# Late retention tiles in an order of their own per engine, three gate products in the drain, gating by groups, table loads ahead

### Which function is being tuned?

```
x = x + xattn(layernorm(x), ctx)          # softmax(ex @ eother^T) @ ctx
n = layernorm(x)
q, k, v = heads(n @ Wq + bq), heads(n @ Wk + bk), heads(n @ Wv + bv)
q, k = rotary_xpos(q, k)
scores = einsum('bhqd,bhkd->bhqk', q, k) * decay_mask
ret = einsum('bhqk,bhkd->bhqd', scores, v)
ret = (ret - mean) / sqrt(var + 1e-5) * gn_w + gn_b       # over (rows, d) of a head
x = x + (silu(n @ Wg + bg) * concat(ret)) @ Wo + bo
x = x + ffn(layernorm(x))                 # logits, softmax, top 2, capacity 256, 8 experts of 512-2048-512
```

### Which lines change?

The late tiles leave the slot scheme. Each engine gets a written order of its own: while tile i is masked and split, tile i + 1 is projected, rotated and turned. Of the four gate products of the second batch, one stays ahead of tile 4's scores; two stand around the last tile's scores and one behind its values, and their banks change. Scaling, gating and splitting go group by group, and an output product waits for a group and not for all four. The transposes of the second layer norm for tiles 0 to 3 move behind tile 7's values, the logits of these tiles behind the second output product. A square root and an exponential on data that nothing needs are put ahead of the real ones, so that their tables are loaded then. The early tiles start at unit 73, 9 units apart, instead of 70 and 10, and the guest work ahead of them moves by one to three units.

```diff
-    FIRST, PERIOD = 70, 10
-    LATE = 8
+    FIRST, PERIOD = 73, 9
     STEPS = 17
-    LATE_SLOTS = LATE * (LT - 1) + STEPS
...
-    MOE_BANKS = ((tp[2], tp[6]), (tp[2], tp[6], tp[7]))
+    MOE_BANKS = ((tp[0], tp[1]), (tp[0], tp[1], tp[4]))
     SMALL = bank[6]
     BANKS = ((2, 3, 6, 7), (0, 1, 4, 5))
-    HEAD_BANK = (2, 7)
-    OUT_BANK = (2, 3, 6, 7, 0, 1, 4, 5)
+    HEAD_BANK = (2, 4)
+    GATE_BANK = (2, 3, 6, 7, 4, 2, 6, 7)
+    OUT_BANK = (2, 3, 6, 7, 2, 6, 7, 5)
...
@@ ScalarE
-            def gates(b):
-
-                if b == 0:
-                    act.wait_ge(sem["bg_in"], 16)
-                    act.wait_ge(sem["s_lo"], GH * QT)
-                else:
-                    act.wait_ge(sem["av"], UNITS)
-                for g in range(GROUPS):
-                    i = b * GROUPS + g
+            def gates(*tiles):
+
+                for i in tiles:
+                    b, g = i // GROUPS, i % GROUPS
+                    if i == 0:
+                        act.wait_ge(sem["bg_in"], 16)
+                        act.wait_ge(sem["s_lo"], GH * QT)
+                    if i == GROUPS:
+                        act.wait_ge(sem["av"], UNITS)
                     act.wait_ge(sem["gate_psum"], i + 1)
-                    act.activation(gate[b][:, g, :], bank[BANKS[b][g]][:, :], ACT.Silu,
+                    act.activation(gate[b][:, g, :], bank[GATE_BANK[i]][:, :], ACT.Silu,
                                    bias=bg[:, g:g + 1], scale=1 / W_SCALE).then_inc(sem["gate"], 1)
...
+            high(LT, "q")
+            kn_high(LT)
+            v_high(LT)
+            high(LT, "k")
+            gates(LT)
+            for i in range(LT, TILES):
+                s_high(i, 0)
+                s_high(i, 2)
+                if i + 1 < TILES:
+                    high(i + 1, "q")
+                    if (i + 1) % QT < LAST:
+                        kn_high(i + 1)
+                    v_high(i + 1)
+                    high(i + 1, "k")
+                    result(i)
+                    state_high(i)
+            gates(5, 6)
+            result(TILES - 1)
+            gates(7)
+            act.activation(hrstd, all_ones[:, 0:GROUPS], ACT.Sqrt).then_inc(sem["ahead"], 1)
+            for i in (0, 1):
+                norm_high(act, s, MOE_BANKS[0], moe, i, i)
             head_root(1)
-            group_scale(1)
-            gated_high(1, range(GROUPS))
+            group_scale(1, (0, 1))
+            gated_high(1, (0,))
+            group_scale(1, (2,))
+            gated_high(1, (1,))
+            group_scale(1, (3,))
+            gated_high(1, (2, 3))
...
@@ VectorE
                 dve.wait_ge(sem["hstd"], b + 1)
+                wait(dve, sem["ahead"], b)
                 link(dve.reciprocal(hrstd, hstd))
...
+            rotate(LT, "q")
             norm_low(dve, s, RET_BANKS[1], sem, 7, TILES + 7)
+            rotate(LT, "k")
             norm_mean(dve, s, moe, batch_tiles(0), 0)
-            for m in range(LATE_SLOTS):
-                late(m, step)
-                if m == 7:
-                    norm_rstd(dve, s, moe, batch_tiles(0), 0)
-                    for i in batch_tiles(0):
-                        norm_apply(dve, s, moe, i, 0)
-                if m == 34:
-                    for i in (0, 1):
-                        norm_low(dve, s, MOE_BANKS[0], moe, i, i)
+            low(LT, "q")
+            kn_low(LT)
+            v_low(LT)
+            low(LT, "k")
+            for i in range(LT, TILES):
+                more = i + 1 < TILES
+                mask(i, 0)
+                mask(i, 2)
+                s_low(i, 0)
+                if more:
+                    rotate(i + 1, "q")
+                s_low(i, 2)
+                if more:
+                    grow(i)
+                    rotate(i + 1, "k")
+                    low(i + 1, "q")
+                    if (i + 1) % QT < LAST:
+                        kn_low(i + 1)
+                    v_low(i + 1)
+                    decay(i)
+                    low(i + 1, "k")
+                    tile_stats(i)
+                    state_low(i)
+            norm_rstd(dve, s, moe, batch_tiles(0), 0)
+            for i in (0, 1):
+                norm_apply(dve, s, moe, i, 0)
+            tile_stats(TILES - 1)
             head_sums(1)
             for i in (2, 3):
+                norm_apply(dve, s, moe, i, 0)
+            head_variance(1)
+            for i in (0, 1):
                 norm_low(dve, s, MOE_BANKS[0], moe, i, i)
-            head_variance(1)
             group_norm(1)
-            gated(1, range(GROUPS))
-            gated_lower(1, range(GROUPS))
+            gated(1, (0, 1))
+            gated_lower(1, (0,))
+            gated(1, (2,))
+            gated_lower(1, (1,))
+            gated(1, (3,))
+            gated_lower(1, (2, 3))
+            for i in (2, 3):
+                norm_low(dve, s, MOE_BANKS[0], moe, i, i)
...
@@ TensorE
                 elif i == LT + 1:
-                    pe.wait_ge(sem["gate"], LT + n + 1)
+                    pe.wait_ge(sem["xt_lo"], 2 * TILES)
+                    if h == "v":
+                        pe.wait_ge(sem["gate"], LT + 1)
                 else:
                     pe.wait_ge(sem["masked"], GH * b + n + 1)
                 if i == 0:
@@ -1349,11 +1400,15 @@
                     pe.wait_ge(sem["masked"], GH * QT)
                     if g == 3:
                         pe.wait_ge(sem["ret"], QT)
-                else:
+                elif g == 0:
                     pe.wait_ge(sem["xt_lo"], 2 * TILES)
                     pe.wait_ge(sem["acc"], UNITS)
+                else:
+                    pe.wait_ge(sem["masked"], GH * (TILES - 1))
+                    if g == 3:
+                        pe.wait_ge(sem["ret"], TILES - 1)
                 for k in range(KD):
-                    last = three(pe, bank[BANKS[b][g]][:, :], w_hi[:, 3, k, g * P:(g + 1) * P],
+                    last = three(pe, bank[GATE_BANK[i]][:, :], w_hi[:, 3, k, g * P:(g + 1) * P],
                                  w_lo[:, 3, k, g * P:(g + 1) * P], xt_hi[:, k, b * SEQ:(b + 1) * SEQ],
...
             def out(i):
                 b, c = i // QT, i % QT
-                pe.wait_ge(sem["g_lo"], (b + 1) * GROUPS)
                 if b == 0:
                     pe.wait_ge(sem["gate"], QT)
                     pe.wait_ge(sem["means"], 1)
                 else:
-                    pe.wait_ge(sem["masked"], GH * TILES)
+                    pe.wait_ge(sem["gate"], TILES)
                     pe.wait_ge(sem["ret"], TILES)
                 for g in range(GROUPS):
+                    if c == 0:
+                        pe.wait_ge(sem["g_lo"], b * GROUPS + g + 1)
...
-            for m in range(LATE_SLOTS):
-                late(m, step)
-                if m in (0, 1):
-                    norm_turn(pe, s, RET_BANKS[1], sem, 6 + m, TILES + 6 + m)
-                if 3 <= m < 7:
-                    gates(LT + m - 3)
-                if m == 31:
-                    pe.wait_ge(sem["masked"], GH * (TILES - 1))
-                    moe_turns(0, 0, 1)
-                if m == 35:
-                    moe_turns(0, 2, 3)
-                    pe.wait_ge(sem["gw_lo"], 1)
-                    logits(0, 1, 2, 3)
+            project(LT, "q")
+            norm_turn(pe, s, RET_BANKS[1], sem, 6, TILES + 6)
+            project(LT, "k")
+            norm_turn(pe, s, RET_BANKS[1], sem, 7, TILES + 7)
+            turn(LT, "q")
+            project(LT, "v")
+            turn(LT, "k")
+            gates(LT)
+            for i in range(LT, TILES):
+                scores(i)
+                if i + 1 < TILES:
+                    project(i + 1, "q")
+                    project(i + 1, "k")
+                    growth(i)
+                    turn(i + 1, "q")
+                    project(i + 1, "v")
+                    turn(i + 1, "k")
+                    values(i)
+            gates(5)
+            gates(6)
+            values(TILES - 1)
+            gates(7)
+            pe.wait_ge(sem["masked"], GH * TILES)
+            moe_turns(0, 0, 1)
             head_means(1)
+            moe_turns(0, 2, 3)
             out(4)
             out(5)
+            pe.wait_ge(sem["gw_lo"], 1)
+            logits(0, 1, 2, 3)
             out(6)
             out(7)
...
@@ experts, ScalarE
+            act.activation(early_exp, s["ident"][:, 0:1], ACT.Exp)
             act.wait_ge(sem["raised"], 1)
             act.activation(raised, shifted, ACT.Exp).then_inc(sem["expd"], 1)
```

More of the change, by code:

```diff
@@ L374, in early @@
                 step(i, r)
[L376 to L381, removed]
     with ExitStack() as ctx:
@@ L403, in attention @@
             "sums", "head_psum", "small", "hvar", "hstd", "gn", "gated", "g_hi", "g_lo",
-            "wo", "x_bo", "x2"]
+            "wo", "x_bo", "x2", "ahead"]
         sem = semaphores(nc, "a_", names)
@@ L670, in head_root, with group_scale @@
                 act.activation(hstd, hvar, ACT.Sqrt).then_inc(sem["hstd"], 1)
-            def group_scale(b):
```

(68 more changed lines are left out.)

### Where does the old version spend its time?

The page is one execution under the profiler, slowest core; times in us unless marked ns, Lnnn a source line. Parts: engine busy times, 40 slices in busy tenths (PEclk is TensorE's granted clock), DMA queues, the critical chain, the costliest instruction groups (busy, mean ns, idle before and its releaser), DMA issues. The chain is left out here.

```text
span 1312.1 us, 21679 instructions
## 1 busy us (share of the span) xinstructions
PE 1240.8 (95%) x7526; PEld 658.0 (50%) x7526; DVE 955.5 (73%) x2026; ACT 678.9 (52%) x1419; POOL 227.4 (17%) x352
## 2 busy tenths in 40 slices
PE   7889999999999999999999999895499999999998
PEld 3434444444444444444444444443367666666664
DVE  6488777777778688787877678686787566656567
ACT  4555554454455444444444562324367766666662
POOL 2221222211211112121222100110370000000023
PEclk9999999999999899999999999986699999999999
DMA  7186877766656455565555332100476676647664
GB/s 258 57 210 155 218 202 207 188 161 153 150 139 145 121 132 147 136 146 129 146 128 142 101 83 57 64 2 1 158 275 227 232 264 232 211 186 259 236 219 131
DMA packets 183657, 210.17 MB, mean 160 GB/s; under 512 B 144631, under 2 KB 145143, under 8 KB 174624
## 3 DMA queue, kind: packets, MB, share of 16 engines
q1 hardware_dynamic: 157264, 121.33, 33.0%
q0 software_dynamic: 26320, 87.91, 21.9%
HBM read 162.72 MB, written 14.16 MB: 135 GB/s over the span
## 5 line engine op out<-in xcount | busy, mean ns | idle before, releaser
L72 PE MATMUL bank<-arena_sb 128*128 128x512 f16 (+2 forms) x1840 | 636.8, 347 | 16.1 <-DVE arena_sb L823 6.7
L73 PE MATMUL bank<-arena_sb 128*128 128x512 f16 (+2 forms) x1840 | 636.5, 346 | 0.0
L74 PE MATMUL bank<-arena_sb 128*128 128x512 f16 (+2 forms) x1840 | 636.0, 346 | 0.0
L72 PEld LDWEIGHTS bank<-arena_sb 128*128 128x128 f16 x1840 | 180.4, 98 | 178.9 <-issue 10.3
L74 PEld LDWEIGHTS bank<-arena_sb 128*128 128x128 f16 x1840 | 180.7, 98 | 158.2 <-issue 2.4
L73 PEld LDWEIGHTS bank<-arena_sb 128*128 128x128 f16 x1840 | 180.5, 98 | 155.3 <-issue 1.9
L771 ACT ACTIVATE arena_sb<-arena_sb 128x1 f32<-128x1 f32 x128 | 26.0, 203 | 368.0 <-DVE arena_sb L1222 368.0
L1902 DVE SCALAR_TENSOR_TENSOR arena_sb<-arena_sb 128x512 f16<-128x512 f32 x256 | 158.0, 685 | 15.9 <-ACT arena_sb L1761 9.2
L462 POOL DMA_DIRECT2D arena_sb<-ctx_t x128 | 68.9, 539 | 562.0 <-DVE arena_sb L823 542.7
L1187 DVE SCALAR_TENSOR_TENSOR XN_sb<-XN_sb,arena_sb,bank 128x512 f32<-128x512 f32 x128 | 95.4, 745 | 74.1 <-PE bank L74 72.5
L1214 DVE TENSOR_REDUCE arena_sb<-bank 128x1 f32<-128x512 f32 x128 | 87.7, 685 | 51.5 <-PE bank L74 51.5
(11 more groups left out here) (232 smaller groups left out, 1250.2 us busy)
## 6 DMA issues: line engine op xcount, KB each, us to landing
arena_sb<-fc SPq DMA_DIRECT2D x64, 1024.0 KB, 5.1
arena_sb<-ctx_t POOLq DMA_DIRECT2D x128, 256.0 KB, 4.0
arena_sb<-ctx_n POOLq DMA_DIRECT2D x128, 256.0 KB, 4.1
arena_sb<-w POOLq DMA_DIRECT2D x5, 1024.0 KB, 8.1
disp<-arena_sb SPq DMA_DIRECT2D x16, 256.0 KB, 4.7
arena_sb<-disp SPq DMA_DIRECT2D x7, 512.0 KB, 5.7
expert_out<-arena_sb SPq DMA_DIRECT2D x7, 512.0 KB, 3.3
arena_sb<-arena_sb SPq DMA_TRANSPOSE x128, 3.1
```

Of the source, the lines that this page charges most:

```text
L72: pe.matmul(out, left_hi, right_hi, start=first, stop=False)
L73: pe.matmul(out, left_hi, right_lo, start=False, stop=False)
L74: return pe.matmul(out, left_lo, right_hi, start=False, stop=last)
```

### What were the times without the change?

| | us |
|---|---|
| median of 3 runs (lowest to highest) | 1314.33 (1313.84 to 1315.89) |
| the profiled execution's own time | 1314.31 |
| its span | 1312.1 |
| TensorE busy (matmul) | 1240.8, 95% |
| VectorE busy | 955.5, 73% |
| ScalarE busy | 678.9, 52% |
| GpSimd busy | 227.4, 17% |

### What was expected?

TensorE was taken to set the time in the loops, and handover waits the stretch between them, about 820 to 935 us. Terms 4.8 + 2 + 1.5 + 0 to 1, less overlap, gave 8 us: 1306.5 us, range 1300 to 1311.5.

### What happened to the run time?

Change in run time: -1.7%.

The changed kernel takes 1291.55 us (median of 5 runs, 1290.31 to 1292.79), against 1314.33 us before (5 runs, 1312.57 to 1315.89): ratio 0.9828, 95% interval 0.9814 to 0.9841, or 22.8 us less. The prediction was 8 us. The profiled execution has a span of 1290.4 us, 21.7 less than before.

The account below looks back on a forecast made before the run.

Parts of the forecast that it names:

- The early part: Context loop: early tiles nine slots apart instead of ten end in the same slot of a loop TensorE fills; gain nothing.
- The periods of the late tiles: Late tiles: with VectorE's work and its wait for the scores, 17 to 17.5 us a tile; three periods give 2 us.
- a count of 16.3 us of VectorE work in a tile: Late tiles: about 16.3 us of VectorE work counted per tile, to which its wait for the scores is added.
- The 18 us from which the forecast started: Late tiles before the change: first scores run from 835.6 to 889.8 us, so a tile takes 18 us.
- the feared rival: Late tiles: fixed engine orders make TensorE and VectorE wait, period 19.5 us, time 1317 us; chance of slower 0.05.
- The gate products: Ahead of tile 4's first scores: two of three gate products go to the drain, so scores start 4.8 us sooner.
- The drain: After the last tile's scores: 1.5 us from faster last values, plus net 1 us or less from the other moves.
- the clock of the last values: Drain: gates 5 and 6 fill the wait for the last mask, so last values run at higher clock; 1.5 us.
- gating by groups: Drain, ahead of the output products: takes some 3 us from TensorE's 8.1 us wait; later groups still arrive too slowly.
- the layer norm work inside the chain: Drain: layer norm work now inside the chain takes 1.5 us back.
- the logits between the output products: Drain: logits placed between the output products cost about 1.5 us.
- The table loads: Square root's load already hidden; early exponential cannot start before the experts' block; both bring nothing.

### Why was the prediction right in its direction and wrong in its size?

The changed kernel took 1291.55 us where 1314.33 was before; forecast were 1306.5 us, with 1300 as the lower bound. Three things make the 22.8 us, each about a third of what the stages show: a handover in the early part (7.1 us), the way to tile 4's scores, mostly two gate products fewer (6.8), and the order of work in the first two periods of the late tiles (8.0). The first was missed and the last sized at a quarter.

**The early part, forecast to bring nothing, brought 6 to 7 us.** The first step that failed: "a loop that TensorE fills: nothing". It was read from waits between 590 and 815 us alone; the wait that the change removes stood at 425 us. There TensorE was sent to transpose normalized tiles in the same unit in which VectorE was to normalize them; it stood 4.7 us and then ran at half clock until 434.1 us. With the early part alone the kernel took 1309.25 against 1315.99 us (ratio 0.9953, 0.9937 to 0.9969), the wait was gone, and the loop ended 7.1 us sooner behind unit 64. With only the transposes moved by one unit it took 1313.04 us, 2.8 us less (median of 10 runs); in its one trace, of a run of 1307.76 us, the loop gained 5.0 of the 7.1 us. Why eight of its runs gained less is not shown.

**The periods of the late tiles (from one tile's first scores to the next one's), forecast at 17 to 17.5 us each, took 15.0 on average.** This is the second step that failed, by its size: three periods gave 8.0 us where 2 were forecast. The order of work was named as the lever, but it was sized by a count of 16.3 us of VectorE work in a tile. VectorE is busy 41.7 us in three periods, 13.9 each. The count added the mean durations of instructions; in a row without waits they overlap (four of 0.68 us took 2.48 us). So the floor was 2.4 us lower. The 18 us from which the forecast started were too long as well: they were read up to the last instruction of tile 7's scores, and from first to first a period took 17.7 us.

The gain lies in the first two periods, 13.7 and 13.9 us instead of 17.9 and 17.6. With the end of the period put back in the old order on three engines these two took 3.2 us more, of which TensorE's values moved alone made 1.2; VectorE's statistics of the old tile then stand ahead of the low parts that the next scores wait for, and TensorE's wait ahead of the scores was 7.3 us in all, 7.6 before and 1.6 in the changed kernel. That the statistics are the part of that order which counts is read from these waits and was not run alone. With q transposed behind v's projection as well they took a further 1.8 us, and the fourth gate product, put back, 2.7. Together that is 7.7 of the 7.9 us. Over all three periods the kernel with the values moved alone took 44.6 us, as its third had full clock.

The third period took 17.5 us, as long as before (17.6). In it three instructions of VectorE took 4.1 us instead of 2.0 while GpSimd added a bias, and TensorE had half clock for 3.4 us behind a wait. So the feared rival, periods of 19.5 us by a fixed order, did not come, but only two of the three periods became short.

**The gate products: the mechanism was right, and a little larger.** Forecast were 4.8 us for two products that leave the place ahead of tile 4's scores; with the products put back that stage was 5.2 us longer. A further 1.6 us there came from the rest of the new order at the start, which was not forecast; in it TensorE's waits for the rotations of q and k fell from 2.3 to 0.9 us. Put back, they cost 6.3 us of the kernel's time in all (ratio 0.9876 against 0.9828). In the profiled executions it is 7.5 us: 5.2 ahead of the scores, 2.6 in the periods, and the drain, with three products less to do, was 0.3 us shorter. The main reason that the move pays is this: the products are 2.6 us each on the critical path in one place and fill idle time in the other.

**The drain was right, and nearly term by term.** From tile 7's scores to the experts' exponential it took 44.8 instead of 46.8 us, 2.0 less; forecast were 1.5 for the clock of the last values and 0 to 1 for the rest. By steps, each from the end of the one before (us, profiled executions):

| step | before | after | gate products put back |
|---|---|---|---|
| start of tile 7's scores to the end of its values | 10.6 | 9.2 | 10.5 |
| to the group norm's variance | 5.7 | 4.6 | 4.3 |
| to its reciprocal | 0.3 | 2.2 | 1.1 |
| to the first output product | 7.0 | 4.0 | 4.0 |
| output products, after with the logits of tiles 0 to 3 | 11.9 | 13.5 | 13.2 |
| to the experts' exponential | 11.3 | 11.4 | 11.4 |

The values ended 1.4 us sooner (forecast 1.5), gating by groups gave 3.0 (some 3), the layer norm work inside the chain took 1.9 (1.5) and the logits between the output products 1.6 (1.5); the 1.2 us ahead of the variance were not forecast. The 1.9 us: two high parts of the layer norm on ScalarE (1.06 us, started at 879.48) put the square root off to 880.43 though the variance was ready at 879.1, and VectorE split the same two tiles ahead of the reciprocal, which started at 881.29.

The 1.5 us of clock were right as a step and brought the time nothing. With the products put back the values ended 1.3 us later, at half clock, and yet the first output product started 19.9 us behind tile 7's scores in both kernels: in the changed one the layer norm work held the reciprocal up for 1.1 us longer.

**The table loads: right.** Before, the square root's load ended at 903.2 us and its operation waited for VectorE until 905.06. At the experts' start ScalarE is seen in the kernel after as

```profile
908.81 1.28 ACT L1822 ACT_TABLE_LOAD   x1 [3.01 <-PEq L111]
910.11 0.20 ACT L1822 ACTIVATE arena_sb<-ident_sb 128x1 f32<-128x1 f32 x1
910.22 0.24 ACT L1824 ACTIVATE arena_sb<-arena_sb 128x64 f32<-128x64 f32 x1
```

and before as

```profile
934.17 1.28 ACT L1752 ACT_TABLE_LOAD   x1 [3.00 <-PEq L111]
935.47 0.26 ACT L1752 ACTIVATE arena_sb<-arena_sb 128x64 f32<-128x64 f32 x1
```

The load starts with the block in both, and the real exponential starts 1.41 us behind the load's start instead of 1.30. The Trainium skill, "ScalarE: Activation LUTs", section "What ACT_TABLE_LOAD costs", gives 1283 ns for the load, and the traces agree (1283 ns).

**The sum.** By stages of the profiled executions: 7.1 (early part) + 6.8 (to tile 4's scores) + 8.0 (periods) + 2.0 (drain) = 23.9 us in the stages that were changed; the 1.4 us at the start are not its work, and of the -3.5 us in the experts no run shows whether they are. With them and -0.1 us behind the last sum the spans differ by 21.7 us. The forecast 8 us had 4.8, 2 and 1.5 to 2.5 in the last three places and nothing in the first.

### What carries over to other kernels?

List all waits of the bottleneck engine over the whole region in which a diff moves anything, those labelled "issue" too: removing one wait of 4.7 us from a loop that looked full went with a gain of 7.1 us. When engines hand tiles back and forth, ask of each engine's list of work, which it does in the written order, whether something that waits late (statistics of the old tile) stands ahead of something that is waited for (low parts of the next). Look at each period and not at their mean, as one may be held by something else. And put independent products of the bottleneck engine into waits of the tail, not ahead of the chain. Take the work of a period from the busy time of a window, not from mean durations, which overlap.

### What did the runs show of the hardware?

- One kernel's runs can fall into two groups: with only the transposes moved, 2 of 10 runs took 1307.7 us (mean granted clock 0.979) and 8 took 1312.5 to 1314.2 us (0.973 or 0.974), and nothing between. The one trace is of the group at 1307.7 us, so the cause is not shown.
- In the drain, products put into a wait cost little. Without them TensorE stood 6.1 us ahead of the last tile's values, which then took 3.5 us at half clock; with two of them in that place it stood 0.9 us and the values took 2.2 us at full clock. In all TensorE was at half clock for 6.8 us with the products (882.5 to 889.3) and for 20.5 us without (876.6 to 897.1), and the drains were 44.8 and 44.5 us long. The Trainium skill, "TensorE: Matmul & The Clock Gate", section "What's actually happening", says that the throttled state is the default and activity releases it, with 1.2 GHz idle and 2.4 GHz busy; the traces agree in that only granted clocks of 0.5 and 1.0 occur, the lower one here behind idle time of TensorE (4.7 us of it in the loop before, 6.1 us in the drain without gate products).
- While GpSimd adds f32 tiles, some of VectorE's instructions, not all, take longer: one of 0.68 us took 1.75 and two of 1.29 together took 2.35 in the changed kernel (848.9 to 855.3 us), and before two of 1.28 together took 3.46 (875.6 to 879.1). Other instructions of VectorE in the same stretch, which read PSUM, took their usual time (four in 2.47 us).
- ScalarE starts a table load while the operation that needs it still waits: the square root's at 901.92 us, its operation at 905.06.
